# Latent attentions in steps of two units in a two-layer decoder kernel

## The diff under test

The latent attentions go by steps of a pair. A step has the scores of both units in a row; the transposes of the previous pair, with this step's query product (layer 0) or the one-part `r_g` (layer 1) between those of its first and second unit; then, in layer 1, the two-part `r_g` and `r_q`; and last the value products, of the pair whose transposes came a step earlier (layer 0) or in this step (layer 1). The inverse of the row sums is a step of its own. Layer 0 has six buffers for transposed weights instead of four. The output products come one to three units earlier in the list. The last feed-forward part's products use the HEADS slot in place of TURN while the attention runs, and are spread over more steps. Two steps of the mixer between, `d_gate` and `d_silu`, change place.

```diff
+TURNED = (3, 2)
...
-            steps += [(5 + 4 * t + k, e) for k, e in (
-                (0, ("f_g", m, 0)), (0, ("f_g", m, 1)), (1, ("f_u", m, 0)), (1, ("f_u", m, 1)), (1, ("f_silu", m)),
-                (2, ("f_product", m)), (3, ("f_scale", m)), (4, ("f_rescale", m)), (5, ("f_exponent", m)),
-                (6, ("f_sum", m)), (7, ("f_round", m)), (8, ("f_t", m)), (9, ("f_y", m)), (10, ("f_add", m)))]
+            pace = (0, 0, 1, 1, 1, 2, 3, 4, 5, 6, 7, 8, 9, 10) if b == NB - 1 else ((0, 1, 2, 3, 2, 4, 5, 6, 7, 8, 9, 10, 11, 12), (0, 1, 2, 3, 2, 4, 5, 6, 7, 7, 8, 9, 10, 11))[t]
+            steps += [(5 + 4 * t + k, e) for k, e in zip(pace, (
+                ("f_g", m, 0), ("f_g", m, 1), ("f_u", m, 0), ("f_u", m, 1), ("f_silu", m), ("f_product", m),
+                ("f_scale", m), ("f_rescale", m), ("f_exponent", m), ("f_sum", m), ("f_round", m), ("f_t", m),
+                ("f_y", m), ("f_add", m)))]
         for k, e in steps:
             forward.setdefault(first + k, []).append(e)
 
     for b in range(NB - 1):
-        tokens(b, H * b + 24)
+        tokens(b, H * b + 22)
...
-                add("r_g", b, g, 0)
+                add("r_g", b, g, 1)
                 if p >= 1:
                     add("r_q", *divmod(p - 1, H // 2))
-                add("r_g", b, g, 1)
+                add("r_g", b, g, 0)
...
-        for i in range(n + 8):
+        out_at = (20, 19)[L]
+
+        def beside(i):
+
             if i % H == 4 and i // H + 1 < NB:
                 add("xt", "BE"[L], i // H + 1)
-            if i < n:
-                add("x_scores", L, i)
-            if 3 <= i < n + 3:
-                add("x_turn", L, i - 3, 0)
-                add("x_turn", L, i - 3, 1)
-            if i < n:
-                add("x_exp", L, i)
-            if 1 <= i <= n:
-                add("x_norm", L, i - 1)
-            if i >= 6 and i % 2 == 0 and i - 6 < n:
-                add("x_heads", L, (i - 6) // 2)
-            p = i // 2 + ahead
-            b, g = divmod(p, H // 2)
-            if L == 0 and i % 2 == 1 and p < n // 2:
-                add("x_q", b, g)
-            if L == 1 and i % 2 == 1 and p <= n // 2:
-                if p < n // 2:
-                    add("r_g", b, g, 0)
-                add("r_q", *divmod(p - 1, H // 2))
-            if L == 1 and i % 2 == 0 and ahead < p <= n // 2:
-                add("r_g", *divmod(p - 1, H // 2), 1)
-            if i >= 21 and (i - 21) % H == 0:
-                add("x_out", L, (i - 21) // H, 0)
-            if i >= 22 and (i - 22) % H == 0:
-                add("x_out", L, (i - 22) // H, 1)
-                add("norm", nxt, (i - 22) // H)
-            if i >= 23 and (i - 23) % H == 0:
-                add("scale", nxt, (i - 23) // H)
+            for t in range(TB):
+                if i >= out_at + t and (i - out_at - t) % H == 0 and (i - out_at - t) // H < NB:
+                    add("x_out", L, (i - out_at - t) // H, t)
+                    if t == TB - 1:
+                        add("norm", nxt, (i - out_at - 1) // H)
+            if i >= out_at + 2 and (i - out_at - 2) % H == 0 and (i - out_at - 2) // H < NB:
+                add("scale", nxt, (i - out_at - 2) // H)
             if i < n and i % H == H // 2 and i // H + 1 < NB:
                 add("kv_turn", L, i // H + 1)
-            if L == 0 and i >= 23 and (i - 22) // H < NB - 1:
-                for e in gating((i - 22) // H).get((i - 22) % H, ()):
+            if L == 0 and i >= out_at + 2 and (i - out_at - 1) // H < NB - 1:
+                for e in gating((i - out_at - 1) // H).get((i - out_at - 1) % H, ()):
                     add(*e)
             if L == 1:
                 for e in forward.pop(i, ()):
                     add(*e)
+
+        pairs = n // 2
+        for p in range(pairs + 4):
+            q = p + ahead
+            if p < pairs:
+                add("x_scores", L, 2 * p)
+                add("x_scores", L, 2 * p + 1)
+            for t in range(2):
+                i = 2 * p + t
+                if 1 <= p <= pairs:
+                    add("x_turn", L, i - 2, 0)
+                    add("x_turn", L, i - 2, 1)
+                if p < pairs:
+                    add("x_exp", L, i)
+                if t == 0:
+                    beside(i)
+                    if L == 0 and q < pairs:
+                        add("x_q", *divmod(q, H // 2))
+                    if L == 1 and q < pairs:
+                        add("r_g", *divmod(q, H // 2), 1)
+            if p < pairs:
+                add("x_inverse", L, 2 * p)
+            if L == 1 and q < pairs:
+                add("r_g", *divmod(q, H // 2), 0)
+            beside(2 * p + 1)
+            if p < pairs:
+                add("x_norm", L, 2 * p)
+            if L == 1 and q <= pairs:
+                add("r_q", *divmod(q - 1, H // 2))
+            if p < pairs:
+                add("x_inverse", L, 2 * p + 1)
+                add("x_norm", L, 2 * p + 1)
+            if 0 <= p - TURNED[L] + 1 < pairs:
+                add("x_heads", L, p - TURNED[L] + 1)
...
-    (HEADS, ("a_heads", "x_heads")),
+    (HEADS, ("a_heads", "x_heads", "f_sel", "f_g", "f_u", "f_t", "f_y")),
...
-        x_PT = carve(work, 3072, 4, LT, S)
+        x_PT = [carve(work, at, LT, S) for at in (3072, 4096, 5120, 6144, 10880, 11904)]
...
-        def turned(i, a):
-
-            return x_PT[:, (2 * (i // 2) + a) % 4, :, i % 2 * P:(i % 2 + 1) * P]
+        def turned(lay, i, a):
+
+            return x_PT[(2 * (i // 2) + a) % (2 * TURNED[lay])][:, :, i % 2 * P:(i % 2 + 1) * P]
...
-                    act.wait_ge(x_inverted, i + 1)
+                    act.wait_ge(x_inverted, NB * H + i + 1)
...
+            def x_inverse(e):
+                _, lay, i = e
+                taken(dve, ("x_scores", lay, i))
+                dve.reciprocal(x_r[:, i % 4, :], x_rs[:, i % 4, :]).then_inc(x_inverted, 1)
+
             def x_norm(e):
                 _, lay, i = e
-                taken(dve, ("x_scores", lay, i))
-                if lay == 1:
-                    dve.reciprocal(x_r[:, i % 4, :], x_rs[:, i % 4, :]).then_inc(x_inverted, 1)
-                    return
-                link(dve.reciprocal(x_r[:, i % 4, :], x_rs[:, i % 4, :]))
-                for a in range(2):
-                    ins = dve.tensor_scalar(x_P[:, i % 3, a, :], x_P[:, i % 3, a, :], x_r[:, i % 4, a:a + 1],
-                                            None, ALU.mult)
-                ins.then_inc(x_norm_ready, 1)
+                if lay == 0:
+                    dve.wait_ge(x_inverted, i + 1)
+                    for a in range(2):
+                        ins = dve.tensor_scalar(x_P[:, i % 3, a, :], x_P[:, i % 3, a, :], x_r[:, i % 4, a:a + 1],
+                                                None, ALU.mult)
+                    ins.then_inc(x_norm_ready, 1)
...
-                if j == 0 and a == 0:
+                if j == 0 and a == 1:
                     dve.wait_ge(r_tables, 32)
-                if j >= 2 and a == 0:
+                if j >= 2 and a == 1:
                     full(dve, ("r_q", *divmod(j - 2, H // 2)))
                     dve.wait_ge(r_ready, 2 * (j - 1))
                 c, q = rotated(a), view(e, 2 - a, S)
```

More of the change, by code:

```diff
@@ L262, in schedule @@
              33: [("xt", "G", 1), ("d_x", 1), ("d_conv", 0, 3), ("d_silu", 0)],
-             34: [("d_conv", 1, 0), ("d_z", 1), ("norm", "D", 2), ("d_conv", 1, 1), ("scale", "D", 2),
-                  ("norm", "G", 2), ("d_conv", 1, 2), ("scale", "G", 2), ("d_gate", 0)],
+             34: [("d_gate", 0), ("d_conv", 1, 0), ("d_z", 1), ("norm", "D", 2), ("d_conv", 1, 1), ("scale", "D", 2),
+                  ("norm", "G", 2), ("d_conv", 1, 2), ("scale", "G", 2)],
              35: [("d_out", 0), ("xt", "G", 2), ("d_x", 2), ("norm", "H", 0), ("d_conv", 1, 3), ("scale", "H", 0),
@@ L303, in schedule @@
     rest = [("xt", "H", 0), ("d_m1", 0, 0), ("d_m1", 0, 1),
-            ("d_out", 1), ("norm", "H", 1), ("d_conv", 2, 2), ("scale", "H", 1), ("d_conv", 2, 3), ("d_silu", 2),
-            ("xt", "G", 3), ("d_x", 3), ("d_m2", 0), ("norm", "E", 0), ("d_conv", 3, 0), ("scale", "E", 0),
+            ("d_out", 1), ("norm", "H", 1), ("d_conv", 2, 2), ("scale", "H", 1), ("d_conv", 2, 3),
+            ("xt", "G", 3), ("d_x", 3), ("d_silu", 2), ("d_m2", 0), ("norm", "E", 0), ("d_conv", 3, 0), ("scale", "E", 0),
             ("d_z", 3), ("d_conv", 3, 1), ("d_gate", 2), ("d_conv", 3, 2),
@@ L938, in x_turn @@
                 full(act, e)
-                free(act.activation(turned(i, a), view(e, LT, P), ACT.Copy), e)
+                free(act.activation(turned(lay, i, a), view(e, LT, P), ACT.Copy), e)
             def m_gate(e):
@@ L1566, in _ @@
                     "a_out": residual,
-                    "x_scores": x_scores, "x_norm": x_norm, "x_heads": x_heads, "x_out": x_out}
+                    "x_scores": x_scores, "x_inverse": x_inverse, "x_norm": x_norm, "x_heads": x_heads, "x_out": x_out}
             for e in steps:
@@ L1756, in x_heads @@
```

(2 more changed lines are left out.)

## The computation

```python
for b in range(4):
    for h in range(16):
        q = layernorm(x[b]) @ Z[h]              # layer 1: rotary positions between two products
        s = q @ rope(kv[b] @ L).T               # 256 x 512, the keys of 64 wide
        p = softmax(s, axis=-1)
        c[b, h] = p @ kv[b]                     # 256 x 64
    x[b] += concat(c[b]) @ U
```

## Baseline

| | |
|---|---|
| median of 3 runs | 1439.48 us (1437.68 to 1445.92) |
| the profiled execution's own time | 1442.85 us |
| its span | 1440.9 us, granted clock 0.96 |
| TensorE busy | 1298.2 us, 90% |
| VectorE, ScalarE busy | 866.9 us (60%), 743.5 us (52%) |
| layer 0 latent stage, scores first and last seen | about 263 to 526 us |
| layer 1 latent stage | about 1012 to 1371 us |
| ScalarE L931 (exponential), L939 (eviction of transposes) | mean 690 and 596 ns |
| TensorE busy in the 290 us from 1060 | 272.25 us |

### One profiled run, no edit

One profiled execution on the slowest core, in us unless ns is written; L12 is line 12 of the kernel. 1 busy time (PEld: TensorE's weight loads), 2 busy tenths in 40 slices (PEclk: granted clock), 3 DMA queues, 4 the chain that ended last, 5 costly groups with the idle time before them and its releaser, 6 DMA issues.

```text
span 1440.9 us, 20725 instructions
## 1 busy us (share of the span) xinstructions
PE 1298.2 (90%) x7490; PEld 888.1 (62%) x7490; DVE 866.9 (60%) x1780; ACT 743.5 (52%) x1910; POOL 261.7 (18%) x286
## 2 busy tenths in 40 slices
PE   6988998898999999899999987997999999989863
PEld 4666665555665668677777766885566556546441
DVE  3687777665757653466455474413765766866654
ACT  3778687675757653111111112222877676776741
POOL 3333233001000001302000011201221222223122
PEclk8999899999999999999999999999999999999995
DMA  6012001200000000111113003020000000000000
GB/s 235 1 67 95 23 1 44 95 1 1 1 1 1 1 1 1 41 39 59 39 39 141 1 1 131 0 110 37 1 1 1 1 1 1 8 1 1 8 1 15
DMA packets 11906, 44.94 MB, mean 31 GB/s; under 512 B 4496, under 2 KB 7312, under 8 KB 9376
## 3 DMA queue, kind: packets, MB, share of 16 engines
q1 hardware_dynamic: 10368, 41.39, 7.7%
q0 software_dynamic: 1008, 2.17, 0.5%
q10 hardware_dynamic: 432, 0.07, 0.0%
HBM read 42.58 MB, written 1.05 MB: 30 GB/s over the span
## 4 chain that ended last, share of the span: by engine, by line
PE 70%; DVE 12%; ACT 9%; issue 6%; POOL 2%; DMA 1%; POOLq 0%; ACTq 0%; DVEq 0%
PE banks L1577 33%; PE banks L1756 8%; PE banks L1744 7%; PE banks L1735 6%; PE banks L1865 4%; ACT work L931 3%; PE banks L1629 2%; DVE x_nm L1208 2%; ACT work L1073 2%; DVE work L1404 1%; PE banks L1868 1%; ACT work L891 1%; DVE a_nm L1172 1%; DVE work L1192 1%; PE banks L1638 1%
## 5 line engine op out<-in xcount | busy, mean ns | idle before, releaser
L939 ACT ACTIVATE work<-banks 128x512 f32<-128x512 f32 x256 | 141.4, 596 | 133.0 <-PE banks L1744 130.9
L931 ACT ACTIVATE work<-banks,x_nm 128x512 f32<-128x512 f32 x256 | 173.7, 690 | 34.2 <-DVE x_nm L1208 33.8
L1744 PEld LDWEIGHTS banks<-ident,work 128*128 128x128 f32 x1024 | 112.1, 143 | 123.3 <-issue 81.5
L1208 DVE TENSOR_REDUCE x_nm<-banks 128x2 f32<-128x1024 f32 x128 | 156.1, 1220 | 44.4 <-PE banks L1735 43.2
L1744 PE MATMUL banks<-ident,work 128*128 128x128 f32 x1024 | 148.7, 287 | 20.9 <-ACT work L921 9.0
L1577 PE MATMUL banks<-XT,fold 128*128 128x256 f32 x608 | 155.3, 392 | 9.5 <-DVE work L1404 7.4
L1735 PE MATMUL banks<-side,work 64*128 64x512 f32 x512 | 146.4, 647 | 1.1 <-ACT work L931 1.1
L1577 PEld LDWEIGHTS banks<-XT,fold 128*128 128x128 f32 x608 | 109.6, 193 | 36.7 <-issue 12.1
L1756 PE MATMUL banks<-work,kvr 128*64 128x256 f32 x1024 | 126.9, 391 | 0.5 <-DVE work L1225 0.5
L891 ACT ACTIVATE work<-banks,a_nm 128x256 f32<-128x256 f32 x256 | 118.3, 485 | 16.7 <-DVE a_nm L1172 14.2
L1577 PE MATMUL banks<-XT,work 128*128 128x256 f32 x384 | 98.1, 402 | 26.8 <-ACT side L870 11.9
(11 more groups left out here) (221 smaller groups left out, 2157.0 us busy)
## 6 DMA issues: line engine op xcount, KB each, us to landing
staged<-in_chunks SPq DMA_DIRECT2D x8, 2304.0 KB, 9.2
staged<-in_m_experts SPq DMA_DIRECT2D x8, 1344.0 KB, 5.9
work<-in_d_w SPq DMA_DIRECT2D x2, 1024.0 KB, 11.6
X<-in_x SPq DMA_DIRECT2D x4, 256.0 KB, 4.6
work<-in_d_win SPq DMA_DIRECT2D x1, 1024.0 KB, 8.1
out_x<-X SPq DMA_DIRECT2D x4, 256.0 KB, 2.1
work<-in_a_wq SPq DMA_DIRECT2D x1, 512.0 KB, 4.2
work<-in_a_wk SPq DMA_DIRECT2D x1, 512.0 KB, 6.7
```

The costliest lines, as they stand in the source:

```text
L931: ins = act.activation(x_P[:, i % 3, a, :], view(scores, 2, LC)[:, a, :], ACT.Exp, bias=x_nm[:, i % 4, a:a + 1], accum_out=x_rs[:, i % 4, ...
L939: free(act.activation(turned(i, a), view(e, LT, P), ACT.Copy), e)
L1208: dve.tensor_reduce(x_nm[:, i % 4, :], view(e, 2, LC), AX.X, ALU.max, negate=True)\
L1744: ins = pe.transpose(view(e, LT, P)[:, k], x_P[:, i % 3, a, k * P:(k + 1) * P], ident[:, :])
```

## Measured

Change in run time: +2.9%.

The changed kernel took 1480.52 us (median of 4 runs, 1478.49 to 1494.21) and the one before 1441.43 us beside it; the ratio is 1.029, with a 95% interval of 1.022 to 1.036. It is slower, by about 39 us. The profiled execution has a span of 1480.7 us.

A forecast was written before the change was run, and what follows sets the result against it. TensorE was taken as the bound in both latent stages. Terms of -3 (layer 0), +3 (layer 1 query products against seams), -6 (forward products) and -2 (drain) summed to -8, so about 1431 us, range 1405 to 1449.

The forecast's parts named there:

- Fewer seams: Both latent stages: two-unit steps drop from five seams to three and seven to three, saving 12 and 22 us.
- a loop of 7.05 us: Layer 0: odd unit's scores need the bank freed by the previous odd unit's exponential; 7.05 us against 6.9 before.
- steps with extra work hide the new loops: Layer 0: steps with extra work hide the exponential wait; 9 of 12 us taken back, leaving -3.
- the two query products share a bank: Layer 1: two-part r_g waits for the one-part r_g's eviction, 0.8 us a step, 25 us, cancelling all 22.
- The forward products on the value products' bank and their slower pace: Layer 1: these remove about 6 us of some 18 us of other idle time.
- The drain: A shorter drain was to save 2 us.

## Review

### Why the prediction was wrong

The forecast was 1431 us, slightly faster; the kernel took 1480.52 us. **The main cause of the measured outcome is TensorE standing still in both attention stages: the products that the new order sets close together meet in one PSUM bank, or need an eviction that comes late in VectorE's or ScalarE's list.** TensorE's idle time went from 21.4 to 56.8 us in the second layer and from 8.1 to 24.9 us in the first. The largest single part is the second layer's two query products, which share one bank: 33.9 us of waiting for the eviction of the first, against 0.4 us before. For the second layer this is shown by a run: with the one-part query product in the value products' bank and the forward products taken out of it, the kernel took 1442.45 us, 38 us less than as changed, and its second attention stage 351.0 us against 392.3 us. For the first layer it is read from the trace.

- *Fewer seams, that is changes between kinds of product, save 12 us in the first layer and 22 us in the second.* Right. With the bank conflicts gone a bare step of the second layer, one with nothing beside the attention, took 9.16 us against 9.86 us, 0.70 us for four seams, or 0.17 us each. That would be 22 us over 32 steps; TensorE's busy time in the stage fell by 17.3 us at an equal clock. In the first layer a step without any wait took 6.56 us against 6.91, again 0.17 us for each of two seams. The Trainium skill, "TensorEngine Tiling (Array Packing)", section Key Properties, says that a change of tiling mode drains TensorE; by that rule a step with fewer changes between 64-row scores, full-size transposes and 64-column value products is shorter, and the trace agrees with 0.70 us.

- *In the first layer the second unit's scores wait for the last exponential, a loop of 7.05 us that takes back 9 of the 12 us.* The mechanism was right and its size too large. The step with this wait took 6.81 us, since evictions and exponentials take 5.0 us and not the 5.3 put in without a row; the wait of 0.25 us is in 13 of the 32 steps. With 3.2 us of longer waits of this kind at the start of the stage, some 6 us in all, as an estimate.

- *In the first layer, steps with extra work hide the new loops, so the sum there is -3 us.* This failed. The new order in the first layer alone took 1463.43 us against 1444.95 us, and the stage grew by 11.7 us in the changed kernel. The extra work does not hide waits, it brings them: transposes and gating products stand in one step right behind one another, and each waits for an eviction on ScalarE, which has two units' evictions and exponentials in a row. A step with gating work, as changed (L1764 are the transposes of attention weights, L1612 those of the gating's input, L957 ScalarE's eviction of the first, L880 its copy of the second):

```profile
431.88 1.04 PE L1764 MATMUL banks<-ident,work 128*128 128x128 f32 x8
434.01 0.66 PE L1612 MATMUL banks<-ident,XN 128*128 128x128 f32 x4 [1.09 <-ACT work L957]
436.41 1.08 PE L1597 MATMUL banks<-fold,XT 128*128 128x64 f32 x8 [1.74 <-ACT XT L880]
```

  ScalarE worked without a break from 430.78 to 436.27 us there, and its copy L880 stood behind two exponentials. Two gaps of 1.09 and 1.74 us in one step undo the gain of a dozen bare ones. In the whole stage TensorE waited 9.1 us behind the eviction of transposes, and before the change no such wait is seen. But moving the extra products to other banks left 22.7 of 25.1 us of idle time, so it is not only the banks; which of the remaining reasons weighs most stays open.

- *In the second layer the two query products share a bank, at 0.8 us a step, 25 us, which cancels the seams.* The mechanism was right, and so was the price of a bare step: 9.93 us with the shared bank against 9.16 us without, 0.77 us, level with 9.86 us before as forecast. What failed is to take that price for every step. It came from one place where VectorE was prompt. In steps with output products or forward work, VectorE's list has other work ahead of the eviction, 3.7 us in one of them, and the wait grows to 3.3 us there. Twelve waits of 1.2 us or more make 27.0 of the 33.9 us.

- *The forward products on the value products' bank and their slower pace remove 6 us.* Wrong in sign for the bank. Value products waited 11.8 us in that bank in the stage, 1.5 us at a time. Waits of transposes behind the copies of queries (9.0 us) and behind forward products (4.2 us) went, but with the forward products put back on the transposes' banks alone all but 0.4 us of them stayed away, so the new order had ended them; the idle time of the stage was 48.8 us then against 56.8 us, and the kernel took 1471.43 us, 9 us less, which is little above the scatter of its runs. The pace by itself was not varied. The Trainium skill, "Perfetto Trace Analysis", section Matmuls, advises that independent groups rotate through different PSUM banks, so that the eviction of one overlaps the next. The trace agrees: the two query products in one bank waited 33.9 us. Putting them in separate banks took off 18 us while the first still met forward products in its new bank, and 38 us with those gone too.

- *The clock* was not in the sum. In the second layer it was 0.97 after and 0.99 before; 2% of 335 us of busy time is some 7 us of the 30 us that this stage lost, as an estimate. In the first layer's stage the same order took 266.8 us in the changed kernel, at 0.99, and 275.4 us at 0.96 with the new order there alone.

- *The drain becomes 2 us shorter.* The end behind the last scores became 3.1 us longer.

- *Not in the sum at all:* the middle between the attentions became 10.7 us shorter, all of it idle time. By the trace the two mixer steps that change place did it: before, TensorE waited there 5.2 us for a gating product on GpSimd and 7.2 us for a copy that stood behind activations on ScalarE, and with these steps moved both waits are under 1 us. Without this gain the change would have lost some 50 us, as an estimate. These two moves were not tried alone; a kernel with the new order in the first layer, but not the moves, has both waits still.

The half of the change in the first layer costs 18.5 us alone and the other half 17.5 us, each uncertain by about 10 us.

### What to carry to other kernels

Before grouping products of one kind to save seams (0.17 us for each change between kinds here), write down which bank each takes and where its eviction stands in the evicting engine's list, in the fullest step and not in the barest; a seam of 0.17 us is soon lost against a wait of 1 to 3 us. Where two products of a step use one bank, test them in separate banks together with every other user of the target bank: here one move took 4.0 us of idle time off the stage, the other 8.0, and both 29.5. Busy TensorE time may fall, as it did here by 5 us, while the kernel gets slower by 39.

### What the runs showed of the hardware

A single wait of 3.33 us in a step was followed by matmuls at the half clock: the group of 8 after it took 2.63 us, and after the next such wait of 3.32 us a group of 8 took 3.78 us, against 1.89 us for the same group at full clock. The length of the wait alone did not decide: after one of 2.29 us in the same kernel such a group took 2.97 us, and with the forward products put back on the transposes' banks it took 1.99 us after one of 3.33 us. The first layer's stage, with the same products and the same 25 us of idle time, ran at a mean granted clock of 0.99 in one kernel and 0.96 in four others, and took 266.8 us in the one and 275.3 to 275.5 us in the others. So gaps on TensorE can cost more than their own length, and by an amount that differs between kernels with the same stage.

A change between kinds of product (64-row scores, full-size transposes, 64-column value products) cost about 0.17 us on TensorE, with nothing waited for: 0.70 us for four in the second layer, 0.35 us for two in the first.
